# Attention and expert kernel: order of sums and block loads, place of the guard's maximum, banks of the shared experts

## The chip, the cores and the metric

The kernel is one program on one core of a Trainium2 chip. The metric is the device time of one execution in microseconds (us): 1364.66 us, the median of 3 runs (1362.85, 1365.58, 1364.66).

## The reference, cut to what matters

The input `x` is 2 x 2048 tokens of 256 numbers, all in float32.

```python
def attention(x):                      # 16 heads of 16; per batch entry
    q, k, v = x @ W_q, x @ W_k, x @ W_v
    latent = (k + v) @ W_down_kv
    k_rec, v_rec = latent @ W_up_k, latent @ W_up_v
    scores = q k_rec^T / sqrt(256) * exp(-0.01 * |i - j|)
    return softmax(scores) @ v_rec @ W_o
def experts(x):
    out = sum over 2 shared experts of (silu(x @ wg_s) * (x @ wu_s)) @ wd_s
    probs = softmax(x @ router_w)      # 16 routed experts, the best 2 of each token
    w = top 2 probs, divided by their sum
    return out + sum over the 2 picked of w * ((silu(x @ wg_r) * (x @ wu_r)) @ wd_r)
x = x + layernorm(attention(layernorm(x)))
x = x + layernorm(experts(layernorm(x)))
```

The softmax of the attention is computed without subtracting the row's maximum, and far scores are replaced by a short polynomial. A guard bounds the scores: each head's projections leave their largest absolute value in `bound` (128 partitions x 2), the maximum over the partitions is taken, and the product is compared with a limit. Only beyond that limit is a second, safe version of everything run. With these inputs it is not run.

## The kernel before, in words

The program has three stages, each a block in which the five engines run their own lists of instructions and meet only by semaphores, with a barrier of all engines between the stages.

1. **Prologue** (to about 107 us): layernorm, projections of the values and the first keys and queries.
2. **Attention** (`attention`, L455): 32 pairs of batch entry and head, n = 0 to 31, each in 16 steps s of 128 keys. At each step TensorE (PE) makes two halves of the scores (L832) in PSUM banks 0 to 5, VectorE (DVE) multiplies the part on the diagonal by a mask (L675) and computes the far chunk as a line (`read_far`, L683), GpSimd (POOL) squares it (L633, L635), ScalarE (ACT) takes the exponentials (L922), and PE multiplies them with the values, with a column of ones for the denominators (L851). At s = 2 of head n DVE copies the sums of head n-1 out of PSUM (`copy_sums`, L709). SyncE (SP) stores them (`store_sums`, L551), waits until they have landed, and reads the row of denominators back, spread over the partitions (`load_denominators`, L559); DVE inverts them (`invert(n-2)`, L715) at s = 0, and SP stores the reciprocals (`store_reciprocals`, L563). SP also loads the keys and queries of head n+1 (`load_halves`, L162 and L164, 3 MB).
   From n = `ROUTED_AT` = 24 on no head needs projections any more. In their place the first token blocks go on: a block r is 512 tokens, blocks 0 to 3 take two heads each. `load_sums(r)` (L1878, L1880) reads a block's sums and reciprocals, `scale(r)` (L1884) multiplies them on DVE at s = 4 of the even head, and then come the product with `W_o` ("Y", L1924), layernorm ("S1", "N1"), residual, second layernorm ("S2", "N2"), transposes ("T2", L1928), logits ("LG", L1933), the picks ("TP"), ranks ("RK"), rows ("PL") and the scatter of the tokens to their experts' rows in DRAM ("SC", L2021).
   SP's order within head n is, before the change: store the parts of the next keys (odd n), `load_halves(n+1)`, at n = 23 the router's constants with `load_sums(0)` and `load_x(0)`, at n = 25, 27, 29 `load_sums` and `load_x` of the next block, then `store_reciprocals(n-2)`, `store_sums(n-1)`, `load_denominators(n-1)`. At n = 26, s = 10, POOL takes the guard's maximum with `partition_all_reduce` (L653), and DVE sets the flag at n = 27 (`set_flag`).
3. **Experts** (the rest of `layer`, L1659, from about 1046 us): a list `ORDER` (L1780 for this version) gives the order of all steps, and every engine walks it and takes what is its own. "U r h" is gate and up product of shared expert h for block r (L2568, L2571) with the silu on ACT (L2486), "H r h" their product on DVE (L2667), "D r" the down product on PE (L2586), "Z r" its copy on ACT (L2491). "DN" and "RD" treat the last two heads' denominators, "LA r" is `load_sums(r)`, "T1 r" is `scale(r)`. "TB" makes the table of routed tiles on DVE. "P b i" is pair i of the 24 pairs of routed tiles of batch entry b: fetch, transposes (L2598), gates and ups (L2616), downs (L2634, L2635), copy on ACT (L2513), store to `y_dram` (L2405). "GA n j" gathers the two results of each token back with indirect DMAs on POOL (L2455), "SM" adds them on DVE (L2700), "F3" makes the third layernorm's factors on POOL (L2461, L2463), "N3" applies them on ACT (L2521), "AD" adds the residual and stores.
   The shared experts of block r use PSUM banks 0 and 1 (`SG`, `SU`) for h = 0, banks 4 and 2 for h = 1, and banks 0 and 1 for the downs. `U r 0` therefore waits for the copies `Z` of block r-1. The silu of h = 1 is written to `gate_s[1]`, which lies where `O_sb` was, so that of block 0 first waits until the last head's sums are stored.

## Time and profile before

| what | value |
|---|---|
| median of the 3 runs | 1364.66 us |
| the profiled execution | 1367.54 us, of which 1362.4 us span |
| PE busy | 1242.5 us (91%) |
| ACT busy | 1016.1 us (75%) |
| DVE busy | 748.3 us (55%) |
| POOL busy | 656.0 us (48%) |
| mean granted clock of TensorE | 0.96 of full speed |
| moved in the slices of the span: 851 to 885 us; 1226 to 1260; 1260 to 1294 | 68; 258; 222 GB/s |

The span runs from the first to the last instruction of the program; what lies around it in the profiled execution is 5.1 us. Busy shares are means over the three stages. In the timeline rows below the first number is the start in us, the second how long the instruction, or the merged group of them, took.

### The profile page before, as it was taken

To read this page: it belongs to the slowest core of one execution; us is meant where nothing else is said; L and a number is where in the kernel's file an instruction comes from. 1 tells how busy PE (TensorE), PEld (TensorE's weight loads), DVE (VectorE), ACT (ScalarE), POOL (GpSimd) and SP (SyncE) were. 2 spreads that over 40 slices of the span, in tenths; PEclk is the share of its full clock that TensorE was granted. 3 is DMA by queue.
4 is the path that set the end of the run, shared out by engine and by line. 5 is a ranking of instruction groups with operands and counts; after the bars stand their busy time and mean duration, and the time that the engine had idled before them with its cause. 6 is when DMAs were issued, how large, how long until landed. Compare 5 with 4: busy or idle time off the path is not lost. (4 is left out here: it accounts for less than half of the span.)

```text
span 1362.4 us, 23752 instructions
## 1 busy us (share of the span) xinstructions
PE 1242.5 (91%) x7920; PEld 499.5 (37%) x7921; DVE 748.3 (55%) x1948; ACT 1016.1 (75%) x1364; POOL 656.0 (48%) x777
## 2 busy tenths in 40 slices
PE   7989999999999999999999899699998897789780
PEld 5722222222222222222222233133333466657540
DVE  5644545455454554545546365457565456666654
ACT  4579898998989989899898788488885145435432
POOL 3535454544545445454455345366664233334474
PEclk9989999999999999999999899799999898899896
DMA  7866677567766657676565857275747425558742
GB/s 210 300 178 151 165 165 227 127 153 223 169 164 137 163 132 176 165 157 164 133 156 149 184 119 173 68 175 134 182 106 144 124 86 171 168 188 258 222 135 83
DMA packets 123469, 220.79 MB, mean 162 GB/s; under 512 B 35217, under 2 KB 76817, under 8 KB 115089
## 3 DMA queue, kind: packets, MB, share of 16 engines
q1 hardware_dynamic: 115920, 201.19, 58.2%
q0 software_dynamic: 6144, 16.79, 3.8%
q10 hardware_dynamic: 1280, 1.25, 0.4%
q8 instruction: 67, 1.10, 0.4%
q14 instruction: 58, 0.47, 0.1%
HBM read 151.78 MB, written 71.57 MB: 164 GB/s over the span
## 5 line engine op out<-in xcount | busy, mean ns | idle before, releaser
L922 ACT ACTIVATE work<-ps 128x1024 f32<-128x1024 f32 (+1 forms) x1024 | 855.1, 928 | 112.5 <-PE ps L832 55.3
L851 PE MATMUL ps<-work 128*32 128x512 f32 x4096 | 549.9, 609 | 16.7 <-POOL work L635 14.9
L633 POOL TENSOR_TENSOR work<-work 128x512 f32<-128x512 f32 x256 | 266.3, 1040 | 373.5 <-DVE work L683 371.8
L832 PE MATMUL ps<-Q_st,K_st 64*128 64x512 f32 x2048 | 389.5, 454 | 15.4 <-DVE work L683 7.8
L832 PEld LDWEIGHTS ps<-Q_st,K_st 64*128 64x128 f32 x2048 | 168.3, 186 | 446.5 <-ACT work L922 379.9
L675 DVE TENSOR_TENSOR ps<-ps,small 128x256 f32<-128x256 f32 (+1 forms) x512 | 184.5, 360 | 226.4 <-PE ps L832 225.7
L683 DVE TENSOR_SCALAR work<-ps 128x512 f32<-128x512 f32 x256 | 176.5, 689 | 184.8 <-PE ps L832 184.8
L635 POOL TENSOR_SCALAR work<-work 128x512 f32<-128x512 f32 x256 | 168.2, 657 | 22.5
L851 PEld LDWEIGHTS ps<-work 128*32 128x32 f32 x4096 | 82.0, 108 | 188.7 <-issue 178.6
L2455 POOL DMA_INDIRECT xT<-y_dram,decay x64 | 64.9, 1014 | 60.9 <-DMA xT<-y_dram,decay 30.2
L2021 POOL DMA_INDIRECT xs_dram<-part,decay x64 | 67.7, 1058 | 46.5 <-DVE decay L2183 20.4
L2616 PE MATMUL ps<-stack,work 128*128 x384 | 55.5, 292 | 0.0
L2616 PEld LDWEIGHTS ps<-stack,work 128*128 128x128 f32 x384 | 51.2, 207 | 0.9 <-issue 0.9
L807 PE MATMUL ps<-xT,w_unit 128*128 128x512 f32 x96 | 47.6, 618 | 0.0
L2586 PE MATMUL ps<-decay,work 128*128 128x256 f32 x128 | 35.3, 436 | 12.6 <-DVE work L2667 12.6
L2674 DVE COPY work<-ps 128x512 f32<-128x512 f32 x48 | 33.0, 688 | 24.1 <-PE ps L2598 23.6
L2598 PE MATMUL ps<-ident,work 128*128 128x128 f32 x192 | 32.8, 296 | 12.4 <-DVE work L2674 12.1
L2521 ACT ACTIVATE work<-work,small 128x256 f32<-128x256 f32 x32 | 16.9, 590 | 34.1 <-POOL small L2463 34.0
L2499 ACT ACTIVATE decay<-ps 128x128 f32<-128x128 f32 x48 | 13.2, 276 | 38.8 <-PE ps L2616 38.8
L618 POOL COPY work<-V_all 128x256 f32<-128x256 f32 x31 | 12.3, 398 | 60.5 <-PE ps L851 59.5
L2634 PE MATMUL ps<-stack,work 64*128 x96 | 35.7, 453 | 4.4 <-ACT work L2513 3.3
L2508 ACT COPY small<-stack 64x256 f32 x48 | 19.3, 402 | 26.2 <-PE ps L2635 25.3
(190 smaller groups left out, 1080.1 us busy)
## 6 DMA issues: line engine op xcount, KB each, us to landing
K_st<-halves_dram SPq DMA_DIRECT2D x248, 256.0 KB, 6.0
Q_st<-halves_dram SPq DMA_DIRECT2D x248, 128.0 KB, 6.2
halves_dram<-work SPq DMA_DIRECT2D x56, 512.0 KB, 3.9
work<-xs_dram SPq DMA_DIRECT2D x96, 128.0 KB
y_dram<-work SPq DMA_DIRECT2D x48, 256.0 KB, 3.0
work<-in_L_attn_x SPq DMA_DIRECT2D x16, 512.0 KB, 7.2
sums_dram<-work SPq DMA_DIRECT2D x32, 256.0 KB, 8.2
halves_dram<-K_st SPq DMA_DIRECT2D x8, 512.0 KB, 4.4
```

The lines of the kernel that those rows point to most:

```text
L633: nc.gpsimd.tensor_tensor(p, p, p, ALU.mult).then_inc(s_["far_sq"], 1)
L635: nc.gpsimd.tensor_scalar(p, p, 0.5, 0.5, ALU.mult, ALU.add).then_inc(s_["far_sb"], 1)
L675: nc.vector.tensor_tensor(own, own, mended, ALU.mult).then_inc(s_["masked"], 1)
L683: nc.vector.tensor_scalar(probs[:, probs_of(turn, s), chunk(c)], ps[:, half_of(turn, s, 0) + c % 2], SCALE, 1.0, ALU.mult, ALU.add).then_i ...
L807: m = nc.tensor.matmul(ps[:, bank], w_unit[:, which, k], xT[:, k, at:at + CH] if isinstance(at, int) else xT[:, k, bass.ds(at, CH)], start ...
L832: m = nc.tensor.matmul(ps[:, half_of(turn, s, k) + c % 2], K_st[tile, par, a, kt * P:(kt + 1) * P], Q_st[tile, par, a, half * CH:(half + 1 ...
L851: m = nc.tensor.matmul(ps[STRIP * c:STRIP * (c + 1), ACC + par], Vg[:, par, kt], probs[:, probs_of(turn, s), chunk(c)], start=s == 0, stop ...
L922: nc.scalar.activation(probs[:, probs_of(turn, s), chunks[0] * CH:(chunks[-1] + 1) * CH], src, ACT.Exp, scale=SCALE).then_inc(s_["exp_done ...
L2021: nc.gpsimd.indirect_dma_start(xs_dram[r // 4], bass.IndirectOffsetOnAxis(ap=at, axis=0), xn[r % 2][:, j], None).then_inc(put_done[r % 2][ ...
L2455: nc.gpsimd.indirect_dma_start(yg[n % 2][:, j, i], None, y_dram[b], bass.IndirectOffsetOnAxis(ap=at, axis=0)).then_inc(fetched(n, j, i), 16)
L2616: m = nc.tensor.matmul(ps[:, GU[g % 2], at:at + P], xsT[:, g % 2, k, a], w_gu[:, k * NE * P:(k + 1) * NE * P][:, bass.ds(experts[i][a], P) ...
L2634: nc.tensor.matmul(ps[:, DOWN[0], 0:D], hT[0:MR, g % 2], w_dr[0:MR, bass.ds(experts[i][0] * 2, D)], start=True, stop=True)
```

## The change

Four things change. (1) SP: `store_sums` and `load_denominators` come ahead of the router's constants and of `load_sums` and `load_x`, and ahead of `store_reciprocals`; DVE inverts at s = 7 and not at s = 0. (2) The last `store_sums` comes ahead of the load of the routed experts' down weights (`weights(1)`, L2299), which no longer waits for the last scores. (3) The guard's maximum goes behind the last scatter on POOL, as a step "BD", and the flag ahead of the sums of part 6 on DVE, as a step "FL"; the small product `after_bd` goes away. (4) The shared experts of blocks 0 to 3 use three pairs of banks (0 and 1, 7 and 3, 4 and 2), the silu of h = 1 has a place of its own (`early_gate`), and the first part of `ORDER` is written anew.

```diff
@@ attention, SP, head n
                         load_halves(sp, K_st, Q_st, halves_dram, n + 1, 1 - par, s_[f"stk{1 - par}"])
                     if n in (4, 8):
                         first_block["fill"](sp, n // 4 - 1)
+                    if n >= 1:
+                        store_sums(n - 1)
+                        load_denominators(n - 1)
+                    if n >= 2:
+                        store_reciprocals(n - 2)
                     if n == ROUTED_AT - 1:
...
                         first_block["load_x"](sp, (n - ROUTED_AT + 1) // 2)
-                    if n >= 2:
-                        store_reciprocals(n - 2)
-                    if n >= 1:
-                        store_sums(n - 1)
-                        load_denominators(n - 1)
@@ attention, SP, behind the heads
-            wait(sp, "sc_ps", B * H * NHALF)
+            store_sums(B * H - 1)
             first_block["weights"](sp, 1)
-            store_sums(B * H - 1)
@@ attention, POOL
-                        if n == ROUTED_AT + 2 and s == 10:
-                            wait(pool, "prep_sb", PREPS)
-                            nc.gpsimd.tensor_tensor(after_bd, bound[:, 0:1], bound[:, 1:2], ALU.mult)
-                            nc.gpsimd.partition_all_reduce(bound_all, bound, P, bass.bass_isa.ReduceOp.max).then_inc(bd_all, 1)
@@ attention, DVE
-                        if s == 0 and n >= 2:
+                        if s == 7 and n >= 2:
                             invert(n - 2)
...
-                        if n == ROUTED_AT + 3 and s == 5:
-                            set_flag()
@@ attention, returned for the steps "BD" and "FL"
+    def reduce_bound(pool):
+        pool.wait_ge(s_["prep_sb"], PREPS + PRIME)
+        nc.gpsimd.partition_all_reduce(bound_all, bound, P, bass.bass_isa.ReduceOp.max).then_inc(bd_all, 1)
@@ layer
+    early_gate = carve(work, 8192, CH)
+    gate_of = lambda r, h: early_gate if by_rows and r < QC and h else gate_s[h]
...
-        ORDER = [("DN", 0), ("TP", 3, 1), ("U", 0, 0), ("RK", 3), ("PL", 3), ("TB", 0, 0), ("TB", 0, 1), ("SC", 3, 0), ("TB", 0, 2), ("TB", 0, 3), ("H", 0, 0), ("U", 0, 1),
-                 ("SC", 3, 1), ("H", 0, 1), ("RD", 0), ("LA", 4), ("SC", 3, 2), ("D", 0, 0), ("Z", 0, 0), ("D", 0, 1), ("Z", 0, 1), ("SC", 3, 3), ("U", 1, 0), ("H", 1, 0),
-                 ("U", 1, 1), ("T1", 4), ("FE", 0), ("H", 1, 1), ("Y", 4), ("D", 1, 0), ("Z", 1, 0), ("S1", 4), ("D", 1, 1), ("Z", 1, 1), ("U", 2, 0), ("N1", 4, 0), ("N1", 4, 1),
-                 ("LX", 5), ("H", 2, 0), ("S2", 4), ("U", 2, 1), ("T1", 5), ("N2", 4), ("H", 2, 1), ("Y", 5), ("T2", 4), ("D", 2, 0), ("Z", 2, 0), ("S1", 5), ("D", 2, 1), ("Z", 2, 1),
-                 ("LG", 4), ("EX", 4), ("U", 3, 0), ("N1", 5, 0), ("N1", 5, 1), ("LX", 6), ("H", 3, 0), ("TP", 4, 0), ("U", 3, 1), ("TP", 4, 1), ("S2", 5), ("H", 3, 1), ("RK", 4),
-                 ("N2", 5), ("D", 3, 0), ("Z", 3, 0), ("D", 3, 1), ("Z", 3, 1), ("PL", 4), ("CA", 4), ("SC", 4, 0), ("SC", 4, 1)]
+        ORDER = [("DN", 0), ("TP", 3, 1), ("U", 0, 0), ("RK", 3), ("PL", 3), ("H", 0, 0), ("U", 0, 1), ("TB", 0, 0), ("TB", 0, 1), ("SC", 3, 0), ("SC", 3, 1), ("H", 0, 1), ("U", 1, 0),
+                 ("RD", 0), ("LA", 4), ("D", 0, 0), ("Z", 0, 0), ("D", 0, 1), ("Z", 0, 1), ("TB", 0, 2), ("SC", 3, 2), ("SC", 3, 3), ("H", 1, 0), ("U", 1, 1), ("TB", 0, 3), ("U", 2, 0),
+                 ("H", 1, 1), ("FE", 0), ("T1", 4), ("D", 1, 0), ("Z", 1, 0), ("D", 1, 1), ("Z", 1, 1), ("H", 2, 0), ("Y", 4), ("U", 2, 1), ("S1", 4), ("U", 3, 0), ("H", 2, 1),
+                 ("N1", 4, 0), ("N1", 4, 1), ("LX", 5), ("D", 2, 0), ("Z", 2, 0), ("D", 2, 1), ("Z", 2, 1), ("H", 3, 0), ("S2", 4), ("U", 3, 1), ("T1", 5), ("N2", 4), ("H", 3, 1),
+                 ("Y", 5), ("T2", 4), ("D", 3, 0), ("Z", 3, 0), ("S1", 5), ("D", 3, 1), ("Z", 3, 1), ("LG", 4), ("EX", 4), ("N1", 5, 0), ("N1", 5, 1), ("LX", 6), ("TP", 4, 0), ("TP", 4, 1),
+                 ("S2", 5), ("RK", 4), ("N2", 5), ("PL", 4), ("CA", 4), ("SC", 4, 0), ("SC", 4, 1)]
...
-    ORDER += [("SC", 7, j) for j in range(CT)]
+    ORDER += [("SC", 7, j) for j in range(CT)] + ([("BD", 0)] if by_rows else [])
...
-    ORDER += sums(6) + [("AD", 5)] + stats(6) + [("F3", 6)] + norm(6)
+    ORDER += ([("FL", 0)] if by_rows else []) + sums(6) + [("AD", 5)] + stats(6) + [("F3", 6)] + norm(6)
...
     def up_banks(r, h):
+        if by_rows and r < QC:
+            return ((4, 2) if h else (7, 3) if r == 1 else (SG, SU))
...
     def down_banks(r):
+        if by_rows and 1 <= r < QC:
+            return 7, 3
...
             def silu(r, h):
-                if r == 0 and h == (1 if by_rows else 0):
+                if r == 0 and h == 0 and not by_rows:
+                    act.wait_ge(*after["read"])
+                if r == QC and h and by_rows:
                     act.wait_ge(*after["read"])
...
             def up(r, h):
-                if h == 0:
+                if by_rows and r < QC:
+                    need(pe, hid_sb, 2 * r if h else 5 if r == 3 else 0)
+                    need(pe, zs_sb, 2 if r == 2 and not h else 0)
+                elif h == 0:
...
             def down(r, half):
                 pe.wait_ge(hid_sb, 2 * r + 2)
+                if by_rows and r in (2, 3):
+                    pe.wait_ge(zs_sb, 2 * r)
```

## Rows read from the trace of the kernel before

**Rows 1.** Busy time by stretch: columns of engines, granted clock (PEclk), DMA share, GB/s.
```profile
780.00:790.00 10.00, 10.00 (x50) 2.92 (x51) 4.55 (x8) 7.70 (x9) 4.16 (x6) 0.69 1.02 220
```

**Rows 2.** Timeline of DVE, the copies of a head's sums (L709), heads 20 to 27.
```profile
689.11 0.68 DVE L709 COPY work<-ps 128x512 f32<-128x512 f32 x1
715.85 0.68 DVE L709 COPY work<-ps 128x512 f32<-128x512 f32 x1
746.94 0.68 DVE L709 COPY work<-ps 128x512 f32<-128x512 f32 x1
780.95 0.68 DVE L709 COPY work<-ps 128x512 f32<-128x512 f32 x1
814.29 0.68 DVE L709 COPY work<-ps 128x512 f32<-128x512 f32 x1
844.29 0.68 DVE L709 COPY work<-ps 128x512 f32<-128x512 f32 x1
890.95 0.68 DVE L709 COPY work<-ps 128x512 f32<-128x512 f32 x1
922.03 0.68 DVE L709 COPY work<-ps 128x512 f32<-128x512 f32 x1
```

**Rows 3.** Timeline of DVE, the inversion in head 24, with what it waited for.
```profile
778.84 0.25 DVE L715 RECIPROCAL small<-small 128x16 f32<-128x16 f32 x1 [8.52 <-DMA small<-sums_dram]
```

**Rows 4.** Line L551's landing times; then timeline of SP's queue in head 23.
```profile
DMA to landing us min/median/max: 4.1/8.2/13.0
...
756.84 0.41 SPq L2274 DMA_DIRECT2D w_qk<-in_L_attn_W_o  x1
...
760.35 0.57 SPq L1880 DMA_DIRECT2D work<-rden_dram  x1
...
775.97 1.72 SPq L559 DMA_DIRECT2D small<-sums_dram  x4
```

**Rows 5.** Timeline of POOL around the guard's maximum, in head 26.
```profile
869.10 0.37 POOL L653 PARTITION_ALL_REDUCE small<-small  x1 [5.63 <-issue]
876.62 1.05 POOL L2030 TENSOR_TENSOR small<-small 128x4 f32<-128x4 f32 x1 [7.14 <-issue]
```

**Rows 6.** Timeline of SP and ACT where attention ends and the experts begin.
```profile
1040.97 1.38 SPq L2299 DMA_DIRECT2D stack<-in_L_ffn_wd_r  x2
...
1045.00 0.35 SPq L551 DMA_DIRECT2D sums_dram<-work  x1
...
1055.92 0.60 ACT L2486 ACTIVATE work<-ps 128x512 f32<-128x512 f32 x1 [7.54 <-DMA sums_dram<-work]
```

**Rows 7.** The chain of work that ended last: start, length, what.
```profile
1047.75 1.72 PE ps L2571 x4
...
1065.22 8.71 DMA work<-rden_dram
```

**Rows 8.** Timeline of PE among the shared experts.
```profile
1061.08 6.20 PE L2586 MATMUL ps<-decay,work 128*128 128x256 f32 x16 [7.84 <-DVE work L2667]
...
1078.86 3.62 PE L2586 MATMUL ps<-decay,work 128*128 128x256 f32 x16
...
1090.87 3.69 PE L1924 MATMUL ps<-w_qk,work 128*128 128x256 f32 x16 [0.58 <-DVE work L1884]
...
1110.46 5.41 PE L2586 MATMUL ps<-decay,work 128*128 128x256 f32 x16 [2.26 <-DVE work L2667]
...
1116.74 1.07 PE L1928 MATMUL ps<-ident,part 128*128 128x128 f32 x8 [0.43 <-ACT work L2491]
```

**Rows 9.** Timeline of ACT, the second layernorm of block 5.
```profile
1111.20 2.08 ACT L1992 ACTIVATE part<-V_all,small 128x256 f32<-128x256 f32 x4 [4.29 <-POOL small L2037]
```

**Rows 10.** Timeline of POOL in the experts' stage: first gather, first third-layernorm factors.
```profile
1221.29 1.00 POOL L2455 DMA_INDIRECT xT<-y_dram,decay  x1 [15.95 <-DMA y_dram<-work]
...
1256.83 1.04 POOL L2461 TENSOR_TENSOR small<-small 128x4 f32<-128x4 f32 x1
```

**Rows 11.** Timeline of DVE, the first sum of part 2.
```profile
1275.78 0.88 DVE L2700 SCALAR_TENSOR_TENSOR work<-xT,decay,work 128x256 f32<-128x256 f32 x2 [4.44 <-DMA xT<-y_dram,decay]
```

More of the change, by code:

```diff
@@ L715, in invert @@
                 nc.vector.reciprocal(rden[:, m % 2], den[:, m % 2]).then_inc(s_["rd_sb"], 1)
-            def set_flag():
-                dve.wait_ge(bd_all, 1)
-                nc.vector.tensor_tensor(bound_new[:, 0:1], bound_all[:, 0:1], bound_all[:, 1:2], ALU.mult).then_inc(bd_link, 1)
-                dve.wait_ge(bd_link, 1)
-                nc.vector.tensor_scalar(flags[:, 0:1], bound_new[:, 0:1], SAFE, None, ALU.is_gt).then_inc(flag, 1)
             def routing_ahead(r, par, s):
@@ L945, in store_last, with set_flag @@
             sp.dma_start(rden_dram[m].rearrange("(p f) -> p f", p=P), rden[:, m % 2]).then_inc(s_["rd_out"], 16)
-    return dict(scaled=(s_["rd_out"], 16 * heads + PRIME), read=(s_["o_out"], 16 * heads + PRIME),
+    def reduce_bound(pool):
+        pool.wait_ge(s_["prep_sb"], PREPS + PRIME)
+        nc.gpsimd.partition_all_reduce(bound_all, bound, P, bass.bass_isa.ReduceOp.max).then_inc(bd_all, 1)
+    def set_flag(dve):
+        dve.wait_ge(bd_all, 1)
+        nc.vector.tensor_tensor(bound_new[:, 0:1], bound_all[:, 0:1], bound_all[:, 1:2], ALU.mult).then_inc(bd_link, 1)
+        dve.wait_ge(bd_link, 1)
+        nc.vector.tensor_scalar(flags[:, 0:1], bound_new[:, 0:1], SAFE, None, ALU.is_gt).then_inc(flag, 1)
+    return dict(reduce_bound=reduce_bound, set_flag=set_flag, scaled=(s_["rd_out"], 16 * heads + PRIME), read=(s_["o_out"], 16 * heads + PRIME),
                 last_denominators=last_denominators, last_reciprocals=last_reciprocals, store_last=store_last)
@@ L2465, in _ @@
             for what, n, *at in ORDER:
-                if what == "S1":
+                if what == "BD":
+                    after["reduce_bound"](pool)
+                elif what == "S1":
                     first_factors(pool, n)
@@ L2485, in silu @@
                 need(act, hid_sb, 2 * (r - 1) + h + 1 if r else 0)
-                nc.scalar.activation(gate_s[h], ps[:, up_banks(r, h)[0]], ACT.Silu).then_inc(silu_sb, 1)
+                nc.scalar.activation(gate_of(r, h), ps[:, up_banks(r, h)[0]], ACT.Silu).then_inc(silu_sb, 1)
             def keep_sums(r, half):
@@ L2666, in hidden @@
                 need(dve, sd_ps, 2 * r)
-                nc.vector.tensor_tensor(hid_s[:, h], gate_s[h], ps[:, up_banks(r, h)[1]], ALU.mult).then_inc(hid_sb, 1)
+                nc.vector.tensor_tensor(hid_s[:, h], gate_of(r, h), ps[:, up_banks(r, h)[1]], ALU.mult).then_inc(hid_sb, 1)
             def slot(b, i):
@@ L2732, in _ @@
                     after["last_reciprocals"](dve)
+                elif what == "FL":
+                    after["set_flag"](dve)
                 elif what == "T1" and by_rows:
```

## The prediction, made before the changed kernel was run

> **What bounds the kernel now.** I read the busy table first: PE 91%, no other engine above 75%. Then the busy time in stretches of 10 us. In attention PE is full in all of them except two places. One is 770 to 790 us, where PE stands still and then runs 10 us at a mean granted clock of 0.69 [rows 1]. The other is 866 to 880 us. The copies of the sums, one per head, measure what both cost [rows 2]. A head with projections takes 31.09 us (715.85 to 746.94) or 26.74 us (689.11 to 715.85), by its parity. Head 24's copy comes 34.01 us after head 23's where 26.74 would be due: 7.27 us lost. The next interval is 33.34 us, the one after it 30.00, then 46.66, then 31.08. Third, the view of waits and the timelines of DVE and POOL name the causes. DVE's inversion in head 24 waited 8.52 us for the denominators [rows 3], because SP had first put the constants, sums and x of block 0 into the queue and read the denominators only at 775.97 [rows 4]. POOL was busy with nothing from 863.47 to 876.62 but 0.37 us of the maximum [rows 5]: 5.63 us ahead of it, 7.14 us behind it. Fourth, in the experts' stage the chain of waits goes from engine to engine: DVE and PE to about 1220 us, then POOL's gathers and their DMAs, and the second half of that stage is a chain in which POOL has little slack [rows 10, 11].
>
> **Part 1: sums ahead of the block's loads.** Removed: the 7.27 us above, and what followed it. The interval of 33.34 us belongs to an even head of block 0; block 0 lacks ranks and scatter, and its odd head took 30.00 against 31.08 of block 1's [rows 2], so 31.1 - 1.1 = 30.0 to 30.2 us would be due: 3.1 us lost while PE's clock was low [rows 1]. Together 10.4 us.
> What is late next: block 0's own data. SP's last load of head 24's keys ends at 756.8; in the new order the store of sums takes the constants' place at 756.84 [rows 4]. It lands after 8.2 us, the median [rows 4], at 765.0; four loads of denominators take 1.72 us of queue and the reciprocals 0.4, so the constants start at 767.2 and not 756.84, 10.4 us later. The last part of `load_sums(0)` was issued at 760.35 + 0.57 = 760.9, so now at 771.3. The same load for block 4 landed 8.71 us after its last issue [rows 7]: 780.0. DVE comes to `scale(0)` at s = 4 of head 24. Without the stall its copy (s = 2) is at 746.94 + 26.74 = 773.7, and two steps of 1.7 us later it is 777.1 plus the mask, 777.5. New wait: 2.5 us. Bounds: 0 (the store lands in 4.1 us) and 7.3 (in 13.0) [rows 4]. I take 2.5, as the median is nearest. While DVE waits, the far chunks and masks behind it wait, and with them PE. Part 1 gives -10.4 + 2.5 = -7.9 us.
> In heads 25, 27, 29 the block's loads also move by about 10 us (8.2 + 1.7 + 0.5), but are wanted a whole head later: nothing. For n < 23 nothing lies between, and the reciprocals go out at s = 7, half a head later, on a queue that has nothing urgent: nothing. The inversion at s = 7 is 0.25 us of an engine that is half idle.
>
> **Part 2: the guard's maximum.** Removed from attention: head 26 took 46.66 us where 31.1 to 31.3 is due [rows 2], so 15.4 us, more than POOL's 13.2 us hole, since PE's clock fell too.
> Added behind the last scatter: 5.63 + 0.37 = 6.0 us on POOL, which waits there 15.95 us for the first gather's input [rows 10]: hidden, with 9.9 us to spare. But the 7.14 us behind the maximum [rows 5] do not belong to it: the next instruction there was a tensor-tensor operation, and the queue shows POOL's configuration being changed ahead of the maximum and again ahead of that operation. In the new place POOL's next operations are indirect DMAs and the next tensor-tensor is the first "F3", at 1256.83 [rows 10], in the midst of the gathers. So I expect the second change there, and POOL late by 7.1 us from there on. That is on the path: DVE already waits 4.44 us for the gathers of part 2 [rows 11], and with DVE stand the pairs of routed tiles, whose last store the gathers of part 4 wait for; ACT, too, would wait for F3 in its order. Price: all of it, 7.1 us, and a little for the full DMA queues: 7.5 us. Bounds: 0 (the change is not needed, or made while POOL is idle) and 11. Part 2 gives -15.4 + 7.5 = -7.9 us. The flag's two tiny DVE operations lie where POOL's gathers bound: nothing.
>
> **Part 3: last sums ahead of the down weights, banks and order of the shared experts.** The last store of sums was issued at 1045.00 behind 2 MB of weights and landed at 1055.9 [rows 6]. Now it lands in about 4.1 us [rows 4]. The weights' issue of 1.38 us [rows 6] now stands ahead of the barrier: +1.4 us for everyone. The denominators' loads queue behind the weights and land near 1057.5, and DVE, with the first two table steps behind the barrier, reaches the reciprocals at 1057.9; before they came behind the product that released PE at 1061.08 [rows 8]. Of these 3.1 us the order of SP's and DVE's steps leaves 2.6: `Y(4)` starts at about 1072.7 and not, 1.4 behind the load that landed at 1073.9 [rows 7], at 1075.3.
> PE: the 7.84 us idle ahead of the first down product, and its 6.20 us at low clock where the same product otherwise takes 3.62 [rows 8], are 10.4 us of PE time. They are filled with U(1,0), as the silu no longer waits 7.54 us for the store [rows 6] and the banks are free. How much reaches the end is another question. After Y(4) PE has two ups of 3.4 (8 products, 4 take 1.72 [rows 7]) and a down, as before; but H(3,0) now stands ahead of S2(4) on DVE and needs D(2). 1072.7 + 3.7 + 6.9 + 3.5 = 1086.8, then H 0.7, S2 2.0 and the scaling 1.2: Y(5) at 1090.8, where it was at 1090.87 [rows 8]. No gain up to there. Behind it, PE is one U and one D shorter: ACT's second norm of block 5 came at 1111.20 and ended at 1113.28 [rows 9], and T2(5) had to wait until 1116.74 for the last D's copies [rows 8]. In the new order H(3,0) is gone from between, so the norm ends about 1112.1 and T2(5) follows at once: 4.6 us earlier at most. But PE now idles ahead of it, as it did ahead of the last D, which then took 5.41 us and not 3.62 [rows 8], and the first such D lost 2.6. The logits and Y(6) will pay this: 2 to 3 us. Part 3 gives -1.7 us; bounds -4.6 and +3 (both at low clock, 1.7 + 3.6 us more, against 4.6, and the barrier's 1.4 on top).
>
> **The sum.** -7.9 - 7.9 - 1.7 = -17.5 us. Against the profiled execution, 1367.54 us (span 1362.4 and 5.1 around it), 1350.0 us. That execution was 2.9 us above the median of the runs; against the median it is 1364.66 - 17.5 = **1347.2 us**.
>
> **Rivals.** (a) *The second change of POOL's configuration costs nothing.* Its place is deduced from one pair of gaps; it may be made right behind the maximum, in the idle 9.9 us. Then -25.0: 1339.7 us. Against it: the 7.14 us came ahead of a tensor-tensor operation. 15%.
> (b) *The stall of head 24 only moves*: block 0's data land as late as the upper bound, or DVE and PE lose clock again, as in rows 1, and part 1 gives -1: 1354.1 us. For it: the loads of keys ahead are 3 MB. Against: the queues are empty once the sums have landed. 13%.
> (c) *The new order starves the routing*: D and H steps of blocks 2 and 3 stand ahead of S2, LG, and PE is cold for LG(5), Y(6) and the first pairs: part 3 gives +3 to +5: 1353 us. 8%.
> (d) *PE stays warm* and part 3 gives the whole 4.6 or somewhat more: 1343.5 us. 9%.
> (e) *Slower than before*: code loads through full DMA queues. Both gaps of rows 5 lie in a slice of the page with 68 GB/s, F3 in slices with 258 and 222. If they stretch as the stores of sums do, 13.0 / 4.1 = 3.2 times [rows 4], the second costs 22.8 us and the first 18.4, of which 2.4 stand out of its 15.95: 25.2 against gains of 25.0, so 1364.9 us. From a factor of 3.2 on it is slower; at 4 it is 7.14 x 4 = 28.6 and 6.9, so 1375 us. Against it: a code load is small, and the tile traffic stops when ACT waits. 3%.
> The forecast has 52%, with its own range of 1343 to 1351.5.
>
> **Range and chances.** From 1338.5, which takes in (a), to 1355, which takes in (b) and (c); left out are (e) and the tails. Within 0.2% (2.7 us), what a measurement can hardly tell from no change, lie part of (e) and the end of (c)'s tail: 2%. Slower: the rest of (e) and what I have not seen, 2%. Faster: 96%.
>
> **What would show it.** Inversions wait for nothing; DVE's `scale(0)` waits 0 to 7 us, expected 2.5, for its data; the interval between the copies of heads 25 and 26 is about 31 us. The maximum lies near 1203 less what attention saved, 5 to 6 us ahead of it, before the first gather, which still starts when `y_dram` has landed. A gap of about 7 us stands ahead of the first F3, and ACT's first N3 waits some 6 us for it. PE has no idle time of over 1 us between 1047 and Y(4), counted from the barrier; Y(5) comes as far behind the barrier as before or nearly so; T2(5) does not wait for a copy of D(3). Wrong would be: no gap at F3 (then (a)), a wait of over 7 us at `scale(0)` (then (b)), a distance from the barrier to S1(6) that is longer than before (then (c)).

## The result, and the profile after it

The changed kernel takes 1352.28 us (median of 4 runs, 1351.10 to 1354.39) against 1364.99 us for the kernel before (4 runs, 1362.85 to 1365.58): a ratio of 0.9911 with a 95% interval of 0.9894 to 0.9929, or 12.2 us less by that ratio (the medians lie 12.7 apart). On a second chip it took 1349.04 us (1345.91 to 1352.29) against 1363.13, ratio 0.9889 (0.9857 to 0.9921), 15.1 us less by the ratio. The forecast was 1347.2 us, 17.5 less than before. The profiled execution took 1354.39 us; its span is 1349.2 us, 13.2 shorter than the 1362.4 before, and its mean granted clock 0.965 against 0.960. The accounting below adds up to those 13.2 us.

Timeline of DVE after the change: the copies of a head's sums, heads 22 to 26 (start, length, engine, line, operation). They answer to [rows 2].
```profile
747.74 0.68 DVE L704 COPY work<-ps 128x512 f32<-128x512 f32 x1
774.47 0.68 DVE L704 COPY work<-ps 128x512 f32<-128x512 f32 x1
812.16 0.68 DVE L704 COPY work<-ps 128x512 f32<-128x512 f32 x1
842.13 0.68 DVE L704 COPY work<-ps 128x512 f32<-128x512 f32 x1
873.44 0.68 DVE L704 COPY work<-ps 128x512 f32<-128x512 f32 x1
```
The intervals are 26.73, 37.69, 29.97 and 31.31 us, where [rows 2] have 34.01, 33.34, 30.00 and 46.66. Two holes were to be closed. The one of the guard's maximum is: 46.66 became 31.31, 15.35 us less. The other moved by one head: the first two intervals together were 67.35 and are 64.42, 2.9 us less where the forecast had 7.9.

Timelines of DVE and then of PE in head 24 (in brackets the idle time ahead, and what ended it), and the busy time by stretch in the same place (columns as in [rows 1]).
```profile
783.33 1.23 DVE L1887 TENSOR_TENSOR work<-work 128x1024 f32<-128x1024 f32 x1 [5.34 <-DMA work<-rden_dram]
791.89 0.24 DVE L710 RECIPROCAL small<-small 128x16 f32<-128x16 f32 x1
...
784.70 3.75 PE L1927 MATMUL ps<-w_qk,work 128*128 128x256 f32 x8 [4.53 <-DVE work L1887]
792.19 1.99 PE L1927 MATMUL ps<-w_qk,work 128*128 128x256 f32 x8
...
778.00:780.00 2.00, 2.00 (x20) 0.52 (x12) 0.00 (x0) 1.97 (x3) 0.08 (x1) 1.00 1.06 140
782.00:784.00 2.00, 0.00 (x0) 0.00 (x0) 0.67 (x1) 0.00 (x0) 0.00 (x0) 0.69 1.11 220
784.00:786.00 2.00, 1.30 (x3) 1.15 (x4) 1.50 (x3) 0.47 (x1) 0.76 (x1) 0.50 1.07 214
```
The inversion waits for nothing (8.52 us in [rows 3]). But `scale(0)` waits 5.34 us for block 0's reciprocals of the denominators. PE, ACT and POOL do nothing at all in 782 to 784, and PE comes back at a granted clock of 0.50, the lower of its two levels, after 4.53 us of idle time. The eight products that follow take 3.75 us, and eight products of the same shape half a head on take 1.99.

Timeline of SP's queue where these loads are issued, after the change.
```profile
757.31 0.42 SPq L551 DMA_DIRECT2D sums_dram<-work  x1
764.87 1.69 SPq L559 DMA_DIRECT2D small<-sums_dram  x4
...
767.20 0.41 SPq L2277 DMA_DIRECT2D w_qk<-in_L_attn_W_o  x1
...
770.70 0.57 SPq L1883 DMA_DIRECT2D work<-rden_dram  x1
771.32 0.81 SPq L1899 DMA_DIRECT2D work<-in_L_attn_x  x1
772.24 1.24 SPq L162 DMA_DIRECT2D K_st<-halves_dram  x1
```
The constants go out at 767.20 and the last load of the reciprocals (L1883) is through the queue at 771.27; the forecast had 767.2 and 771.3. It had landed by 783.33, 12.6 us after its issue began at 770.70. Block 4's load in [rows 7] took 8.71 us counted in the same way, from the start of the issue; the forecast added these 8.71 us to the issue's end, which made it 0.6 us longer than its own row.

Timeline of POOL where attention is over: the guard's maximum, the first gather, the first third-layernorm factors. Then ACT's and DVE's first steps behind them, and last, from the view of line L2464, what POOL's queue did ahead of the factors (number, shortest, median and longest in ns, first and last start in us).
```profile
1190.40 0.37 POOL L936 PARTITION_ALL_REDUCE small<-small  x1 [5.93 <-issue]
1202.62 1.19 POOL L2458 DMA_INDIRECT xT<-y_dram,decay  x1 [11.84 <-DMA y_dram<-work]
...
1245.55 1.05 POOL L2464 TENSOR_TENSOR small<-small 128x4 f32<-128x4 f32 x1 [7.88 <-issue]
...
1246.92 1.09 ACT L2528 ACTIVATE work<-work,small 128x256 f32<-128x256 f32 x2 [6.05 <-POOL small L2466]
...
1262.40 0.88 DVE L2712 SCALAR_TENSOR_TENSOR work<-xT,decay,work 128x256 f32<-128x256 f32 x2 [3.69 <-DMA xT<-y_dram,decay]
...
L2464 POOLq MODIFY_POOL_CONFIG  x2: 32/32/32, 1237.8 to 1237.8; - x2
```
The maximum is hidden in POOL's wait, as [rows 10] promised: 15.95 us there, 11.84 + 0.37 + part of 5.93 here. The other gap, 7.14 us in [rows 5], is now in the midst of the gathers: 7.88 us ahead of F3, which in [rows 10] had none. It starts where the queue changes POOL's configuration, at 1237.8; in the kernel before the same pair of changes stood at 869.4, ahead of L2030 in [rows 5]. ACT waits 6.05 us for it. From the first gather to F3 it takes 42.93 us, and took 35.54; from the first gather to the end 5.5 us more than before.

Timeline of PE at the barrier and among the shared experts, after the change. It answers to [rows 7] and [rows 8].
```profile
1030.06 3.75 PE L2578 MATMUL ps<-xT,w_qk 128*128 128x512 f32 x4 [3.29 <-PEq L546]
1036.46 1.96 PE L2578 MATMUL ps<-xT,w_qk 128*128 128x512 f32 x4
...
1043.41 3.70 PE L2598 MATMUL ps<-decay,work 128*128 128x256 f32 x16
...
1057.26 3.62 PE L1927 MATMUL ps<-w_qk,work 128*128 128x256 f32 x16
...
1075.30 3.69 PE L1927 MATMUL ps<-w_qk,work 128*128 128x256 f32 x16 [0.67 <-DVE work L1887]
...
1096.92 1.94 PE L1931 MATMUL ps<-ident,part 128*128 128x128 f32 x8 [2.09 <-ACT part L1995]
...
1100.73 1.86 PE L1936 MATMUL ps<-small,xT 128*128 128x16 f32 x16
1102.44 3.70 PE L1927 MATMUL ps<-w_qk,work 128*128 128x256 f32 x16
```
PE no longer waits 7.84 us for the first down product, which comes at 1043.41 and takes 3.70 and not 6.20 us. But the first up product starts 3.23 us behind the last copy (1026.83), 1.72 later than before (1.51), and its four matmuls take 3.75 us where the next four take 1.96.

So the 13.2 us are: +0.8 ahead of head 20; -2.9 in heads 23 and 24; -15.35 in head 26; +1.7 at the barrier; -2.9 from there to the first gather; +5.5 from there to the end. Each term is the difference of two executions, one of each kernel. How much a single execution can scatter shows in the copy of head 20's sums: in the fourteen traces of this case it starts anywhere from 687.96 to 691.08 us.

### The profile page after: what moved, and what is told of

It reads as the page before. It is cut to its first block and busy times, and to the rows that moved or that the text cites. A ratio compares the mean times of both kernels' runs of the same rounds, so it can differ in the third digit from the quotient of the medians.

```text
span 1349.2 us, 23755 instructions
## 1 busy us (share of the span) xinstructions
PE 1237.4 (92%) x7920; PEld 499.1 (37%) x7921; DVE 748.0 (55%) x1948; ACT 1015.5 (75%) x1364; POOL 658.1 (49%) x776
## 5 line engine op out<-in xcount | busy, mean ns | idle before, releaser
L678 DVE TENSOR_SCALAR work<-ps 128x512 f32<-128x512 f32 x256 | 176.6, 690 | 187.6 <-PE ps L819 187.6
L2506 ACT ACTIVATE decay<-ps 128x128 f32<-128x128 f32 x48 | 13.2, 275 | 39.1 <-PE ps L2628 39.0
L2578 PE MATMUL ps<-xT,w_qk 128*128 128x512 f32 x64 | 34.3, 663 | 5.5 <-PEq L546 3.3
```

The costliest lines, as they stand in the source:

```text
L678: nc.vector.tensor_scalar(probs[:, probs_of(turn, s), chunk(c)], ps[:, half_of(turn, s, 0) + c % 2], SCALE, 1.0, ALU.mult, ALU.add).then_i ...
L2578: m = nc.tensor.matmul(ps[:, g_bank], w_su[0][:, k, h], x(k), start=k == 0, stop=k == KD - 1)
```

## Experiments

There are two theories to part. **A**: each of the three parts does what the accounting says, and what was missed is part 1's new wait, set by loads that land late among the next head's keys. **B**: the missing 5 us are not in head 24 but in part 3, whose barrier and cold first product hold up the routing, so that weights issued later would bring them. The first four runs do one part alone, the next four change one thing of the changed kernel, or three together, the last four are the changed kernel itself and three versions beside it. Each group of four ran on one chip of its own, on which the kernel before took 1360.30 us (31 runs), 1361.38 (11 runs) and 1363.13 (11 runs).

One distance is used throughout, as it leaves out what attention does: from the last copy of sums to the first gather. It was 177.0 us before and is 175.8 after.

**Part 1 alone.** The block of sums is issued ahead of the block's loads, and the inversion is at s = 7.
```diff
+                    if n >= 1:
+                        store_sums(n - 1)
+                        load_denominators(n - 1)
+                    if n >= 2:
+                        store_reciprocals(n - 2)
                     if n == ROUTED_AT - 1:
...
-                    if n >= 2:
-                        store_reciprocals(n - 2)
-                    if n >= 1:
-                        store_sums(n - 1)
-                        load_denominators(n - 1)
...
-                        if s == 0 and n >= 2:
+                        if s == 7 and n >= 2:
                             invert(n - 2)
```

> The kernel before with part 1 alone: sums and denominators ahead of the block's loads, inversion at s = 7. Theory A (the missing gain lies in head 24: block 0's loads, now between the 3 MB of keys ahead and the 3 MB of keys behind, land 12 us after their last issue and not 8.7, DVE waits 5.3 us for them and PE's clock falls again): heads 23 and 24 together 64.4 us between their copies' neighbours as in the changed kernel (67.35 before), so 3 us faster, 1362 us. Rival B (part 1 is worth the forecast 7.9 us, and what is missing was lost where the parts meet): 1357 us.

Measured: 1360.17 us, ratio 0.9992 (0.9974 to 1.0010): no change that can be measured. Timeline of DVE in head 24 of this kernel, three rows of it.
```profile
774.12 0.68 DVE L709 COPY work<-ps 128x512 f32<-128x512 f32 x1
...
782.48 1.22 DVE L1884 TENSOR_TENSOR work<-work 128x1024 f32<-128x1024 f32 x1 [4.84 <-DMA work<-rden_dram]
...
810.40 0.68 DVE L709 COPY work<-ps 128x512 f32<-128x512 f32 x1
```
The wait at `scale(0)` is there without parts 2 and 3. Heads 23 and 24 took 26.75 + 36.28 = 63.0 us; the three other kernels of this chip, whose order is that of before, took 66.7, 65.2 and 65.4. So part 1 gains 2 to 4 us in the trace of one execution. In the times the change lies between 3.5 us less and 1.4 us more, so that the forecast of 7.9 us is out for this kernel. It also shows that the low clock of the first up product is no matter of part 3 alone: here, behind the old 1.57 us of idle time, four matmuls took 3.65 us.

**Part 2 alone.** The maximum goes behind the last scatter, the flag ahead of `sums(6)`.
```diff
-                        if n == ROUTED_AT + 2 and s == 10:
...
-                            nc.gpsimd.partition_all_reduce(bound_all, bound, P, bass.bass_isa.ReduceOp.max).then_inc(bd_all, 1)
...
-    ORDER += [("SC", 7, j) for j in range(CT)]
+    ORDER += [("SC", 7, j) for j in range(CT)] + ([("BD", 0)] if by_rows else [])
```

> The kernel before with part 2 alone: the guard's maximum behind the last scatter, the flag late. Theory A: head 26 goes from 46.7 to 31.3 us, a gap of 7 to 8 us appears ahead of the first F3, of which 5.5 us reach the end: 9.9 us faster, 1355 us. Rival B (the gap at F3 is not on the path of this kernel, whose tail is the old one): 15.4 us faster, 1349.6 us. The blind forecast was 7.9 us: 1357 us.

Measured: 1355.71 us, ratio 0.9955 (0.9936 to 0.9974). Timeline of POOL, the maximum and the first F3.
```profile
1192.87 0.37 POOL L937 PARTITION_ALL_REDUCE small<-small  x1 [5.78 <-issue]
...
1248.51 1.05 POOL L2459 TENSOR_TENSOR small<-small 128x4 f32<-128x4 f32 x1 [7.08 <-issue]
```
Head 26 took 31.29 us where the three kernels with the maximum in attention took 47.42, 46.01 and 46.00. The gap at F3 is 7.08 us, and F3 is 43.2 us behind the first gather. Both halves of the step are thus tied to this edit and to no other. The same shows in the distance from the first gather to the end of the span: 140.0 to 141.1 us in the four kernels that take the maximum in attention, 145.4 to 146.7 in the six that take it late and have nothing behind it. In the times this part gives 6.1 us less by the ratio, between 3.5 and 8.7: the forecast 7.9 is within that, the 9.9 of the accounting (15.35 - 5.5) is not.

**Part 3, the last store alone.**
```diff
-            wait(sp, "sc_ps", B * H * NHALF)
-            first_block["weights"](sp, 1)
             store_sums(B * H - 1)
+            first_block["weights"](sp, 1)
```

> The kernel before with its last store of sums ahead of the down weights, and nothing else. Theory A: SP comes to the barrier 1.4 to 1.7 us later, PE idles longer and starts the first gate product at low clock; the reciprocals come behind DVE's table steps as before: about 1.5 us slower, 1366.5 us. Rival B (the store's landing was what the stage waited for): 2 us faster, 1363 us.

Measured: 1365.71 us, ratio 1.0038 (1.0020 to 1.0057): slower, by about 5 us. Timeline of PE, the first up product.
```profile
1044.10 2.79 PE L2567 MATMUL ps<-xT,w_qk 128*128 128x512 f32 x4 [3.29 <-PEq L546]
```
It starts 3.23 us behind the last copy, and the distance to the first gather is 179.8 us, 2.7 to 4.2 more than in the two runs above (177.1 and 175.6). The idle time of 7.80 us ahead of the first down product is still there, as in [rows 8]: without the new order of the experts, the earlier store only costs. The trace shows 2.8 us of that cost up to the first gather, and none behind it.

**Part 3, banks and order alone.** Everything of part 3 but the store: three bank pairs, the early gate, the new list of steps.
```diff
+        if by_rows and r < QC:
+            return ((4, 2) if h else (7, 3) if r == 1 else (SG, SU))
...
+        if by_rows and 1 <= r < QC:
+            return 7, 3
```

> The kernel before with the three bank pairs, the separate silu place and the new order alone; the store of sums stays behind the weights and the barrier where it was. Theory A (banks and order carry the gain of part 3, the store carries a loss): first gather 3 to 4 us earlier, 1361.5 us. Rival B (the routing chain binds and the order gains nothing): 1364 to 1365 us.

Measured: 1360.82 us, ratio 1.0004 (0.9987 to 1.0022): no change that can be measured. Timeline of PE, the first up product and T2(5).
```profile
1042.55 1.96 PE L2591 MATMUL ps<-xT,w_qk 128*128 128x512 f32 x4 [1.57 <-PEq L546]
...
1109.11 1.94 PE L1944 MATMUL ps<-ident,part 128*128 128x128 f32 x8 [2.09 <-ACT part L2008]
```
The distance to the first gather is 173.1 us, 3.9 less than in the trace of before and 2.5 to 4.1 less than with parts 1 and 2 alone, which have the old experts' order. That gain of one execution is not in the median of ten. Of the kernel before there is no trace on this chip, so it can't be said whether that kernel, too, was shorter there in this stage. In the traces the two halves of part 3 add up, +2.8 and -3.9 against the -1.2 of the whole change. The timed ratios of the four parts do not: they give -1.1, -6.1, +5.2 and +0.5 us, -1.5 together with 5 us of uncertainty, and the change, on another chip, gives -12.2. So the accounting by terms rests on the traces; the times of the single parts do not bear it out, and this stays open.

**A tiny operation behind the maximum.** The changed kernel with one tensor-tensor operation of 128x1 on POOL, right behind the maximum.
```diff
         nc.gpsimd.partition_all_reduce(bound_all, bound, P, bass.bass_isa.ReduceOp.max).then_inc(bd_all, 1)
+        nc.gpsimd.tensor_tensor(after_bd, bound[:, 0:1], bound[:, 1:2], ALU.mult)
```

> The changed kernel with one tensor-tensor of 128 x 1 on POOL right behind the guard's maximum, which nothing waits for. Theory A (POOL's configuration is changed back ahead of the first tensor-tensor, wherever that is): the gap of 7.9 us moves from F3 into POOL's idle time ahead of the first gather, 10 to 12 us long; ACT's wait of 6 us at N3 goes; 5.5 us faster than the changed kernel, 1347 us. Rival B (the gap would be hidden by the waits for the gathers' DMAs): 1352 us as it was.

Measured: 1342.92 us (1341.32 to 1347.60), ratio 0.9871 (0.9851 to 0.9891). Timeline of POOL.
```profile
1187.74 0.37 POOL L936 PARTITION_ALL_REDUCE small<-small  x1 [5.66 <-issue]
1195.06 0.18 POOL L937 TENSOR_TENSOR small<-small 128x1 f32<-128x1 f32 x1 [6.95 <-issue]
1199.20 1.19 POOL L2459 DMA_INDIRECT xT<-y_dram,decay  x1 [3.95 <-DMA y_dram<-work]
...
1233.86 1.07 POOL L2465 TENSOR_TENSOR small<-small 128x4 f32<-128x4 f32 x1
```
The gap goes where the first tensor-tensor operation behind the maximum stands: 6.95 us ahead of the tiny one, inside POOL's wait for `y_dram`, and none ahead of F3, which comes 34.7 us behind the first gather and not 42.9. This settles the step: it is the return from the reduction to ordinary operations that costs, indirect DMAs don't trigger it, and its place can be chosen. From the first gather to the end it is 138.2 us here, and 140.9 to 144.0 in the three later kernels that have the tiny operation. How much of the time is the operation's own gain is less sure: the changed kernel did not run on this chip (its ratios elsewhere were 0.9911 and 0.9889), and in this execution `scale(0)` waited 4.20 us and head 24 took 35.95, 1.7 less than in the changed kernel, where no edit differs.

**Block loads first again.** The changed kernel with SP's old order in a head; the inversion stays at s = 7.
```diff
-                    if n >= 1:
-                        store_sums(n - 1)
-                        load_denominators(n - 1)
-                    if n >= 2:
-                        store_reciprocals(n - 2)
...
                         first_block["load_x"](sp, (n - ROUTED_AT + 1) // 2)
+                    if n >= 1:
+                        store_sums(n - 1)
+                        load_denominators(n - 1)
+                    if n >= 2:
+                        store_reciprocals(n - 2)
```

> The changed kernel with SP's order of before within a head (block's loads, then sums and denominators, then reciprocals), but the inversion left at s = 7. Theory A (the inversion at s = 7 alone frees the old stall, and the sums ahead only delay block 0's loads): neither DVE's 8.5 us nor its 5.3 us is there, head 24 takes 30 us and not 37.7: 7.5 us faster than the changed kernel, 1344.8 us. Rival B (the denominators come too late for s = 7 as well, or the next keys do): 0 to 3 us faster.

Measured: 1347.78 us (1346.32 to 1348.87), ratio 0.9901 (0.9886 to 0.9917). Timeline of DVE, copies of heads 22 to 24.
```profile
747.71 0.68 DVE L704 COPY work<-ps 128x512 f32<-128x512 f32 x1
774.45 0.68 DVE L704 COPY work<-ps 128x512 f32<-128x512 f32 x1
805.28 0.68 DVE L704 COPY work<-ps 128x512 f32<-128x512 f32 x1
```
The intervals are 26.74 and 30.83, together 57.6 us against 64.4 in the changed kernel and 67.4 before. So in the trace nearly all of the 10 us that part 1 went for comes from moving the consumer, the inversion, by half a head; the reordering of the queue was not needed for it and took most of it back. All four kernels with this order take 30.8 us for head 24, the six with the new order 32.8 to 38.2. This speaks for A. The times do not show it here: 7.5 us less than the changed kernel were expected, and the ratio of 0.9901 is not told apart from the changed kernel's 0.9911 and 0.9889 on other chips.

**Weights behind the barrier.** The changed kernel with `weights` issued behind the barrier and the last loads of denominators.
```diff
             store_sums(B * H - 1)
-            first_block["weights"](sp, 1)
...
                     after["last_denominators"](sp)
+                    first_block["weights"](sp, 1)
```

> The changed kernel with the down weights' load issued behind the barrier and behind the last denominators' loads. Theory A: the barrier comes 1.4 us earlier, PE's first gate product runs at full clock (3.5 us and not 6.2), the denominators' loads have no 2 MB ahead: 2 to 4 us faster, 1349.5 us. Rival B (the load of block 4's sums, which then shares the queue with the weights, comes later and eats it): 1351 to 1353 us.

Measured: 1351.13 us (1348.79 to 1354.79), ratio 0.9925 (0.9907 to 0.9944). Timeline of SP's queue, DVE's scaling of block 4, and then, from head 24, DVE's scaling of block 0, the next copy and PE's first products.
```profile
1035.35 0.83 SPq L931 DMA_DIRECT2D rden_dram<-small  x2
1041.91 0.63 SPq L1880 DMA_DIRECT2D work<-sums_dram  x1
...
1051.91 1.23 DVE L1886 TENSOR_TENSOR work<-work 128x1024 f32<-128x1024 f32 x1 [8.93 <-DMA work<-rden_dram]
...
781.75 1.23 DVE L1886 TENSOR_TENSOR work<-work 128x1024 f32<-128x1024 f32 x1 [2.77 <-DMA work<-rden_dram]
808.30 0.68 DVE L703 COPY work<-ps 128x512 f32<-128x512 f32 x1
...
783.12 1.97 PE L1926 MATMUL ps<-w_qk,work 128*128 128x256 f32 x8 [1.97 <-DVE work L1886]
```
The barrier takes its old 1.51 us, and the first up product its 1.95 at full clock. But the small store of reciprocals, now behind 2 MB of weights, lets SP go on only 6.6 us after its issue (2.0 us in the changed kernel), DVE waits 8.93 us, and the distance to the first gather is 176.6 us. B's remedy brings nothing.

Head 24 is another matter. Its code and queue order are those of the changed kernel, and yet `scale(0)` waits only 2.77 us here, close to the forecast 2.5. PE idles 1.97 us, its eight products take 1.97, the granted clock stays at 1.00, and heads 23 and 24 take 59.55 us, 7.8 less than before, which is what the forecast gave part 1. In the six kernels with this queue order the wait was 2.77, 4.20, 4.84, 5.10, 5.34 and 5.51 us, for loads that landed 10.0 to 12.6 us after the start of their issue, and where PE idled 3.40 us or more the eight products took 3.35 to 3.75.

**All three together.** The tiny operation, loads first, weights later.

> The changed kernel with all three: tensor-tensor behind the maximum, loads first with the late inversion, weights behind the barrier. Theory A (they lie in different places and add up): 5.5 + 7.5 + 2.5 = 15.5 us faster than the changed kernel, about 1337 us. Rival B (where one wait goes another stands behind it): 1341 to 1346 us.

Measured: 1343.38 us (1337.73 to 1347.77), ratio 0.9855 (0.9834 to 0.9876). Heads 23 and 24 take 57.5 us, F3 has no gap, and the scaling of block 4 waits 9.97 us; the distance to the first gather is 178.8. It is not told apart from the tiny operation alone.

**The changed kernel once more**, to have it on one chip with the next three.

> The changed kernel itself, so that the three below have it on the same chip. By its first comparison 0.991 of the kernel before. What stands open is its spread: head 24's two intervals took 64.4 us in its profile and 62.7 to 63.0 in two others with the same order there.

Measured: 1349.04 us, ratio 0.9889 (0.9857 to 0.9921). The pattern repeats: 26.74 and 37.78 us for heads 23 and 24, 5.10 us of wait at `scale(0)`, 7.33 us ahead of F3, first up product at 3.75 us, 174.8 us to the first gather.

**Last store behind the weights again**, the rest as changed.
```diff
-            store_sums(B * H - 1)
+            wait(sp, "sc_ps", B * H * NHALF)
             first_block["weights"](sp, 1)
+            store_sums(B * H - 1)
```

> The changed kernel with the last store of sums again behind the down weights' load, and with its wait for the last scores. Theory A (that edit is a loss also here: barrier 1.7 us later, U(0,0) at low clock, and DVE's table steps hide the later landing): 1.5 to 3 us faster than the changed kernel. Rival B (in the new order the reciprocals are the chain, and they come 1 to 2 us later): 0 to 1 us slower than the changed kernel.

Measured: 1349.94 us (1347.40 to 1353.98), ratio 0.9902 (0.9869 to 0.9935). The first up product is back at 1.57 us of idle time and 1.96 us, and the distance to the first gather is 171.7 us, 3.2 less than in the run above. In the time the two can't be told apart; in this execution the gap ahead of F3 was 8.37 us, 1.0 more, and head 24 took 0.45 more.

**Tiny operation and loads first**, the two edits that act in different stages.

> The changed kernel with the tensor-tensor behind the maximum and with the loads first and the late inversion; the weights' load stays ahead of the barrier. Theory A (the two gains of 9.4 and 4.5 us seen alone add up, and the loss of the kernel with all three lay in the weights behind the barrier, which held back the reciprocals' store by 6.5 us): 13 us faster than the changed kernel, some 1338 us where before is 1361. Rival B (they share something): 9 to 10 us.

Measured: 1340.66 us (1339.37 to 1344.86), ratio 0.9834 (0.9803 to 0.9866): 22.6 us less than before, the fastest of all. Timeline of DVE in head 24, then of POOL.
```profile
775.91 1.26 DVE L1888 TENSOR_TENSOR work<-work 128x1024 f32<-128x1024 f32 x1
783.05 0.24 DVE L710 RECIPROCAL small<-small 128x16 f32<-128x16 f32 x1
...
1189.26 0.18 POOL L937 TENSOR_TENSOR small<-small 128x1 f32<-128x1 f32 x1 [7.09 <-issue]
1193.11 1.19 POOL L2459 DMA_INDIRECT xT<-y_dram,decay  x1 [3.67 <-DMA y_dram<-work]
```
Neither `scale(0)` nor the inversion waits, head 24 takes 30.82 us, and F3 comes 35.3 us behind the first gather. It is 8.4 us faster than the changed kernel on the same chip, with no run of the one in the range of the other. The spans of the profiled executions are 12.1 us apart, and the two gaps that went are 7.0 and 7.3 us; the medians thus show less than the traces, as for the parts above. The tiny operation alone did not run on this chip, and its ratio of 0.9871 (0.9851 to 0.9891) overlaps with this one, so what the order of the loads adds in time, some 5 us by the two ratios, is likely but not shown.

**The same with the weights behind the first three fetches of the experts' tiles.**
```diff
                         fetch(n, i)
+                    if n == 0 and by_rows:
+                        first_block["weights"](sp, 1)
```

> The kernel of after_two with the down weights' load behind the first three fetches of routed tiles, when the loads for block 4 have landed. Theory A: the barrier comes 1.7 us earlier, U(0,0) runs at full clock, reciprocals and block 4's loads have an empty queue, block 5's loads still land in time: 2 to 4 us faster than after_two. Rival B (block 5's loads now queue behind 2 MB and hold back Y(5)): the same as after_two or 1 to 2 us slower.

Measured: 1343.41 us (1342.71 to 1345.92), ratio 0.9855 (0.9821 to 0.9888): its median is 2.7 us behind the version above, and the ranges overlap. Timeline of DVE, the scaling of block 5.
```profile
1069.05 1.23 DVE L1887 TENSOR_TENSOR work<-work 128x1024 f32<-128x1024 f32 x1 [6.42 <-DMA work<-rden_dram]
```
Block 4 is earlier (Y(4) 24.6 us behind the first up product and not 27.6), but block 5's loads now stand behind the 2 MB and its scaling waits 6.42 us: Y(5) at 49.1 and not 45.7, 179.1 us to the first gather. In both later places the loads behind the weights waited longer, and neither gained any time over the changed kernel's place, right ahead of the barrier.

## Why the prediction was right or wrong, step by step

**Direction and size.** The forecast was 17.5 us less, and 12.2 was measured (15.1 on the second chip). The time lies in the range, 0.8 us outside the forecast's own one of 1343 to 1351.5. All three mechanisms that the forecast named are in the traces; the sizes of the terms are another matter.

**Part 1, stall removed.** Right: none of the 30 inversions waits, and with nothing else in the way the two intervals are 57.6 us, 9.8 less than before; forecast 10.4.

**Part 1, the new wait.** This is the step that failed, by size. The issue times were right to 0.1 us. The landing was taken from block 4's load, 8.71 us after the start of its issue; here it took 12.6 us, the wait was 5.34 us (2.77 to 5.51 in five other kernels with this order) and not 2.5, inside the stated bounds of 0 to 7.3. With it fell a price that stood only in rival (b): the clock. PE came back at 0.50 after 4.53 us of idle time, and head 24 took 37.69 us and not the 30.8 without the wait, 6.9 us for 5.34 us of wait. The term came out at -2.9 and not -7.9: 2.8 of these 5.0 us are the longer wait, 1.5 the slow stretch behind it, 0.6 the stall itself, which gave back 9.8 us and not 10.4. In the one kernel whose wait was 2.77 us the first was 0.3 us and the second was not there, and the two heads took 7.8 us less than before. A likely reason is the choice of the neighbour row: here `load_halves(25)`, 3 MB of keys, goes into the queues from 772.24 on, right behind. But the traffic was the same in all six kernels, and the landing still differed by 2.6 us; how much is due to the constants ahead, how much to the keys behind and how much to the single execution was not tried. The sum also needed the price of the low clock, which [rows 1] showed for the same engine and place (0.69 over 10 us).

**Part 2, what attention gains.** -15.4 forecast, -15.35 measured.

**Part 2, the second gap.** Forecast 7.1 us ahead of F3; 7.88 measured, and 7.08 to 8.37 in the other kernels without the tiny operation. ACT waits 6.05 us (forecast some 6). Of it 5.5 us reached the end, not 7.5. Part of it may have met slack behind F3, as DVE's wait for the gathers of part 2 did not grow with it (4.44 us in [rows 11], 3.69 now); where the 2 us went was not followed further. Rival (a) is out in this order; with one tiny operation more its gap is hidden. By the Trainium skill (GPSIMD Engine Reference, 2.1 Instruction dispatch), the first call to a freshly loaded POOL kernel pays about 6 us: the gaps ahead of the maximum, 5.56 to 5.93 us, agree, and those of the way back, 6.95 to 8.37, are longer.

**Part 3.** The barrier was to cost 1.4 us and cost 1.72. Y(4) was to come 2.6 us earlier and came 2.3; Y(5) at no gain, and came 0.2 later; T2(5) up to 4.6 earlier, and came 4.1, all counted from the first up product. To the first gather it makes -1.2 us with the barrier; the part's forecast was -1.7. That nearness is in part luck. The forecast's own terms, -4.6 at most, 2 to 3 for the low clock and 1.4 at the barrier, come to between -1.2 and -0.2, and -1.7 comes out of them only if the barrier is left out; its upper bound, 1.7 + 3.6 - 4.6 + 1.4, is 2.1 and not 3. And not all was seen: the first up product at low clock was not forecast (3.75 us, where the next takes 1.96), and the store alone made the kernel before about 5 us slower, though in the changed kernel putting it back brought nothing that can be measured. The low clock came, but not for the steps named: T2(5) takes 1.94 us where it took 1.07, while LG(5) takes 1.86 and Y(6) 3.70 in both kernels. From T2(5) to Y(6) it is 5.52 us and was 3.93, a price of 1.6 where 2 to 3 was forecast.

**The sum by terms.** -2.9 for -7.9; -15.35 + 5.5 = -9.9 for -7.9; -1.2 for -1.7; and +0.8 us ahead of head 20, which nothing in the change explains. Two misses of opposite sign, 5.0 and -2.0 us, made the total better than its largest term; that is luck. Rival (b) is nearer to the time, 1354.1 us against 1352.28 where the forecast had 1347.2. Its sign, a wait of over 7 us at `scale(0)`, did not come; its second condition, that PE loses clock again, did, and the stall moved for the larger part: -2.9 us is left, where (b) had -1. (c), (d) and (e) are out.

## What to carry to other kernels

When an engine stalls on data that is read back late, try to move the consumer first: in the traces half a head's delay of one 0.24 us operation took 9.8 us out of two heads, and the reordering of the producer's queue beside it gave back 2.0 to 7.4 us of that, since here it made another load late. (In the times this advantage is not clear of the noise.) Where an engine has to change its configuration for one operation, count both ways, find the instruction that pays for the way back, and put a tiny one of that kind where the engine is idle anyway. For a transfer's landing take a row with the same traffic around it and allow for its scatter, and add to a new wait of PE the slow stretch behind it. And read what a part is worth from the times as well: here the parts' terms in the traces add up, and their times do not.

## What the hardware showed that was not expected

- The same kind of load landed 8.71 us after the start of its issue in the experts' stage, and 10.0 to 12.6 us after it between constants and 3 MB of keys. A small store of reciprocals held up SP for 6.6 us when 2 MB of weights had gone out 6 to 8 us ahead of it, and for 2.0 us in the changed kernel, where they had gone out 14 to 16 us ahead.
- The same eight products took 1.97 us behind 1.97 us of idle time of PE, and 3.35 to 3.75 us behind 3.40 to 4.71 us of it.
- The first product at the barrier takes 1.95 us for four matmuls, or 2.67, 2.79, 3.41, 3.65 or 3.75. Behind 1.57 us of idle time it was 1.95 or 1.96 us in seven kernels and 3.65 in one, behind 3.28 or 3.29 us it was never under 2.67.
- The way back from the reduction costs 6.95 to 8.37 us, more than the way there (5.56 to 5.93). In every kernel the first tensor-tensor operation pays it; the 18 indirect DMAs ahead of F3 did without.
- Gains that single traces show (3.9 us for the banks, 3.2 for the store put back) can be absent from the medians of 6 to 10 runs of the same kernel. Why is open; a single execution scatters by as much (the wait at `scale(0)` by 2.7 us, the start of head 20's copy by 3.1).
